# The rows' stage of a graph attention layer: two groups side by side, nine tile slots, another order of row groups

### Which function is being tuned?

```python
h = relu(layernorm(x))                      # x: 4096 x 256, adj: 4096 x 4096 of 0 and 1
type_sum = adj @ h                          # the mask product
attn_a = sigmoid(concat([type_sum, h]) @ Wa.T + ba)
attn_b = sigmoid(concat([type_sum, h]) @ Wb.T + bb)
hh = h @ W_sa
scores = (hh @ a_left)[:, None] + (hh @ a_right)[None, :]
e = where(adj != 0, exp(-leaky_relu(scores, 0.01)), 0)
x_a = (e / (sum(e, axis=1) + 1e-5)) @ hh
x_b = adj @ (h @ W_gcnb) + b_gcnb
out = x + sigmoid(attn_a * x_a + attn_b * x_b)
```

### What does the change do?

All 32 mask tiles of groups 0 and 1 come before the attention, the two groups of a row pair one behind the other. The rows' stage has nine slots: three more lie in memory where `g_lo` lies later, so the first three writes of `g_lo` wait for the last mask tile in each. The three first tiles of g are loaded by the sync queue ahead of the last two mask tiles instead of by ScalarE's queue after the stage. The row groups are taken in the order 2, 3, ..., 7, 0, 1, so the own rows of the first group are row pairs 4 and 5, and their twelve dot products move from pairs 0 to 2 to pairs 4 to 6. The loads of gate rows, biases and weights move from ScalarE's queue into the sync queue. The second group ends at attention pair 3 instead of 5.

```diff
-    LATE = 5
-    FIRST = 2
+    MORE = 3
+    TURN = 2
...
-    ENDS = [-2, 5, 23, 41, 58, 83, 100, 117]
-    CONV = []
-    for q in range(PG):
-        CONV.append((0, q))
-        if q >= LATE:
-            CONV.append((1, q - LATE))
-    BEFORE = list(CONV)
-    for q in range(PG - LATE, PG - LATE + FIRST):
-        BEFORE.append((1, q))
+    ENDS = [-2, 3, 23, 41, 58, 83, 100, 117]
+    BEFORE = [(g, q) for q in range(PG - 2) for g in range(2)] + [(g, q) for g in range(2) for q in (PG - 2, PG - 1)]
     AFTER = [[] for _ in range(NPAIR)]
-    AFTER[1].append((1, PG - 3))
-    AFTER[3].append((1, PG - 2))
-    AFTER[5].append((1, PG - 1))
...
+    def conv_slot(k):
+        if k < SPLIT:
+            return k % (RAW + MORE)
+        if k < SPLIT + MORE:
+            return RAW + k - SPLIT
+        if k in (len(BEFORE) - 2, len(BEFORE) - 1):
+            return RAW + k - (len(BEFORE) - MORE)
+        return k % (RAW // 2)
...
+    def rows_of(g):
+        return (g + TURN) % NG
...
+        pd = ExitStack()
+        raw_more = sbuf(pd, "raw_more", [P, MORE, 2, GW], F32)
+        pd.close()
         g_lo = sbuf(top, "g_lo", [P, RH, 2, GW], F32R)
...
+        def tile(t):
+            slot = SLOT[t][0]
+            return raw[:, slot, :, :] if slot < RAW else raw_more[:, slot - RAW, :, :]
...
             load_x(sp, 0)
-            load_adj(sp, "conv", 0)
             load_x(sp, 1)
-            for k in range(1, len(BEFORE)):
+            for k in range(len(BEFORE)):
+                if k == 6:
+                    sp.dma_start(gate_bc[:, :, :].rearrange("p c f -> p (c f)"), gate_rows.to_broadcast((P, 2 * D))).then_inc(gate_in, 16)
+                    sp.dma_start(bias_bc[:, :], biases.to_broadcast((P, D + 2))).then_inc(bias_in, 16)
+                if k == 12:
+                    sp.dma_start(wraw[:, :, :].rearrange("p c f -> p (c f)"), weights).then_inc(w_in, 16)
+                if k == len(BEFORE) - 2:
+                    for p in range(RAW // 2):
+                        load_adj(sp, "g", p)
                 load_adj(sp, "conv", k)
...
-                    if q - XN < 2:
-                        act.wait_ge(own_done, 8 + 4 * (q - XN))
+                    if q - XN in (2 * TURN, 2 * TURN + 1):
+                        act.wait_ge(own_done, 8 + 4 * (q - XN - 2 * TURN))
...
-                if p == 0:
-                    for i in range(RAW // 2):
-                        load_adj(act, "g", i)
-                else:
+                if p:
                     to_hi(p - 1)
...
                 if p >= RH:
                     dve.wait_ge(attn_done, 2 * (p - RH) + 2)
+                else:
+
+                    dve.wait_ge(conv_done, 2 * max(k for k in range(len(BEFORE)) if conv_slot(k) == RAW + p) + 2)
...
-                if q < 2:
-                    for k in (2 * q, 2 * q + 1):
-                        dots_l(0, xn[:, k, :], k)
-                if q == 1:
+                t = q - 2 * TURN
+                if t in (0, 1):
+                    for k in (2 * t, 2 * t + 1):
+                        dots_l(0, xn[:, (2 * (q - t) + k) % (2 * XN), :], k)
+                if t == 1:
                     dve.wait_ge(gate_in, 16)
-                if q in (1, 2):
-                    for k in (2 * q - 2, 2 * q - 1):
-                        dots_gate(0, xn[:, k, :], k)
-                if q == 2:
+                if t in (1, 2):
+                    for k in (2 * t - 2, 2 * t - 1):
+                        dots_gate(0, xn[:, (2 * (q - t) + k) % (2 * XN), :], k)
+                if t == 2:
                     own_bias(0)
                 dots_r(q)
...
-                if g == 0:
+                if g < 2:
                     pe.wait_ge(xl16_done, q + 1)
```

More of the change, by code:

```diff
@@ L81, in build @@
                 last[i] = t
-        t, i = ("conv", k), (k % RAW if k < SPLIT else k % (RAW // 2))
+        t, i = ("conv", k), conv_slot(k)
         SLOT[t] = (i, SLOT[last[i]][1] + 1 if i in last else 1, last.get(i))
@@ L175, in build @@
         xg_in = sem("xg_in")
-        adj_in = [sem(f"adj_in{i}") for i in range(RAW)]
+        adj_in = [sem(f"adj_in{i}") for i in range(RAW + MORE)]
         l_stored = sem("l_stored")
@@ L258, in load_adj @@
             g, q = CONV[i] if kind == "conv" else (i // PG, i % PG)
-            eng.dma_start(raw[:, slot, :, :].rearrange("p s i -> p (s i)"), adjt[g * PG + q, :, :]).then_inc(adj_in[slot], 16)
+            eng.dma_start(tile((kind, i)).rearrange("p s i -> p (s i)"), adjt[g * PG + q, :, :]).then_inc(adj_in[slot], 16)
         def load_x(eng, q):
@@ L274, in load_xg @@
                     sp.wait_ge(own_done, own_dots(g))
-                sp.dma_start(xg[:, :, :], xb[:, g, :, :]).then_inc(xg_in, 16)
+                sp.dma_start(xg[:, :, :], xb[:, rows_of(g), :, :]).then_inc(xg_in, 16)
             def load_res(g):
@@ L281, in load_res @@
                     sp.wait_ge(out_done, 16 * g)
-                sp.dma_start(xres[:, :, :], xb[:, g, :, :]).then_inc(res_in, 16)
+                sp.dma_start(xres[:, :, :], xb[:, rows_of(g), :, :]).then_inc(res_in, 16)
             def store_out(g):
                 sp.wait_ge(fin_done, g + 1)
-                sp.dma_start(ob[:, g, :, :], xres[:, :, :]).then_inc(out_done, 16)
+                sp.dma_start(ob[:, rows_of(g), :, :], xres[:, :, :]).then_inc(out_done, 16)
             load_x(sp, 0)
-            load_adj(sp, "conv", 0)
             load_x(sp, 1)
-            for k in range(1, len(BEFORE)):
+            for k in range(len(BEFORE)):
[7 more added lines that the diff above has]
+                        load_adj(sp, "g", p)
                 load_adj(sp, "conv", k)
@@ L311, in _ @@
                 sp.wait_ge(fin_done, NG + ib)
-                sp.dma_start(ob[:, NG - 1, ib, :], xres[:, ib, :]).then_inc(out_done, 16)
+                sp.dma_start(ob[:, rows_of(NG - 1), ib, :], xres[:, ib, :]).then_inc(out_done, 16)
             sp.wait_ge(out_done, 16 * (NG - 1 + GB))
@@ L400, in _ @@
                            ACT.Copy).then_inc(abc_done, 1)
-            act.dma_start(gate_bc[:, :, :].rearrange("p c f -> p (c f)"), gate_rows.to_broadcast((P, 2 * D))).then_inc(gate_in, 16)
-            act.dma_start(bias_bc[:, :], biases.to_broadcast((P, D + 2))).then_inc(bias_in, 16)
             def norm(q):
@@ L469, in norm_own @@
                 act.wait_ge(xg_in, 16 * g)
-                b = g * GB + k
+                b = rows_of(g) * GB + k
                 act.activation(xg[:, k, :], xg[:, k, :], ACT.Relu, bias=nmr[:, b:b + 1], scale=rstd[:, b:b + 1]).then_inc(xg_done, 1)
@@ L509, in _ @@
                     to_cap(q - 1)
-                if q == 1:
-                    act.dma_start(wraw[:, :, :].rearrange("p c f -> p (c f)"), weights).then_inc(w_in, 16)
                 if q == 7:
@@ L617, in to_g @@
                 dve.scalar_tensor_tensor(out=g_all[:, p % RG, n % 2, :], in0=e_ps[:, n % 2, :], scalar=cap[:, j:j + 1],
-                                         in1=raw[:, SLOT["g", p][0], n % 2, :], op0=ALU.min, op1=ALU.mult).then_inc(stt_done, 1)
+                                         in1=tile(("g", p))[:, n % 2, :], op0=ALU.min, op1=ALU.mult).then_inc(stt_done, 1)
             def to_lo(p):
@@ L768, in conv @@
                     j = 2 * q + h
-                    m = raw[:, SLOT["conv", k][0], h, :].bitcast(BF16).rearrange("p (i t) -> p i t", t=2)[:, :, 1]
+                    m = tile(("conv", k))[:, h, :].bitcast(BF16).rearrange("p (i t) -> p i t", t=2)[:, :, 1]
                     for f in range(2):
@@ L895 @@
     kc = d // P
-    adjt = np.asarray(adj).reshape(n // GW, GW, n // GW, P, 2, 2).transpose(0, 2, 4, 3, 5, 1).reshape(-1, P, 2 * GW)
+    adjt = np.asarray(adj).reshape(n // GW, GW, n // GW, P, 2, 2).transpose(0, 2, 4, 3, 5, 1)
+    adjt = np.roll(adjt, -2, axis=0).reshape(-1, P, 2 * GW)
     w = np.zeros((kc, P, 2 * d + 2), x.dtype)
```

### What did one profiled run look like?

How to read it: one execution, slowest core, us unless ns; L and a number is a source line. 1 busy time by engine, 2 the same in 40 slices (tenths; PEclk the granted TensorE clock), 3 DMA queues, 4 the chain that set the end, 5 groups by cost and what they waited for, 6 DMA issues and landing times.

```text
span 672.2 us, 8971 instructions
## 1 busy us (share of the span) xinstructions
PE 642.6 (96%) x2967; PEld 435.1 (65%) x3016; DVE 514.3 (77%) x926; ACT 397.1 (59%) x603; POOL 379.9 (57%) x204
## 2 busy tenths in 40 slices
PE   4599899999999999999999999999999999999996
PEld 2144477667676676666667677667666676666785
DVE  3976799767787687858867599797976787566695
ACT  5576658465664645637556476573854565654663
POOL 5555455545465445654466456865485547545494
PEclk9699899999999999999999999999999999999999
DMA  8698965776677766956587555975688667776340
GB/s 331 212 338 307 367 221 191 258 225 215 192 257 266 225 193 221 331 199 201 206 271 276 171 176 187 330 250 187 192 274 274 215 191 238 247 246 193 122 157 32
DMA packets 45982, 154.35 MB, mean 230 GB/s; under 512 B 6256, under 2 KB 6896, under 8 KB 45936
## 3 DMA queue, kind: packets, MB, share of 16 engines
q1 hardware_dynamic: 22464, 79.70, 35.4%
q10 hardware_dynamic: 23472, 74.09, 32.9%
HBM read 149.56 MB, written 4.21 MB: 229 GB/s over the span
## 4 chain that ended last, share of the span: by engine, by line
PE 93%; DMA 3%; DVE 2%; issue 1%; POOL 1%; ACT 1%; ACTq 0%; DVEq 0%
PE attn_ps L792 17%; PE attn_ps L793 17%; PE attn_ps L794 17%; PE conv_ps L776 16%; PE conv_ps L775 14%; PE post_ps L818 2%; PE post_ps L820 2%; PE post_ps L819 2%; PE attn_ps L775 1%; DMA xin<-in_x 1%; PE attn_ps L776 1%; DMA raw<-in_adjt 1%; PE post_ps L862 1%; DMA wst<-in_wsat 1%; DVE junk L584 1%
## 5 line engine op out<-in xcount | busy, mean ns | idle before, releaser
L364 POOL TENSOR_TENSOR esum<-esum,g_all 128x1024 f32<-128x1024 f32 x120 | 295.1, 2459 | 241.5 <-DVE g_lo L624 240.2
L624 DVE TENSOR_TENSOR g_lo<-g_all,g_hi 128x1024 fp32r<-128x1024 f32 x128 | 196.7, 1536 | 81.1 <-ACT g_hi L447 80.6
L447 ACT ACTIVATE g_hi<-g_all 128x1024 fp32r<-128x1024 f32 x128 | 135.2, 1056 | 186.6 <-PE attn_ps L794 174.5
L792 PE MATMUL attn_ps<-g_hi,x_hi 128*128 128x512 f32 x508 | 209.0, 411 | 1.5 <-DVE s_lo L632 1.5
L793 PE MATMUL attn_ps<-g_hi,x_lo 128*128 128x512 f32 x508 | 198.6, 391 | 0.0
L794 PE MATMUL attn_ps<-g_lo,x_hi 128*128 128x512 f32 x508 | 198.4, 390 | 0.0
L617 DVE SCALAR_TENSOR_TENSOR g_all<-e_ps,cap,raw 128x512 f32<-128x512 f32 x256 | 178.9, 739 | 17.8 <-ACT e_ps L440 12.8
L440 ACT ACTIVATE e_ps<-lbc,nr 128x512 f32<-128x512 f32 x256 | 166.0, 678 | 21.3 <-DVE g_all L617 12.6
L776 PE MATMUL conv_ps<-raw,xl 128*128 128x512 bf16 x448 | 174.3, 389 | 3.5
L775 PE MATMUL conv_ps<-raw,xh 128*128 128x512 bf16 x403 | 157.7, 391 | 2.6 <-DMA raw<-in_adjt 2.6
L792 PEld LDWEIGHTS attn_ps<-g_hi,x_hi 128*128 128x128 f32 x508 | 95.4, 188 | 25.1 <-issue 1.9
(11 more groups left out here) (84 smaller groups left out, 474.7 us busy)
## 6 DMA issues: line engine op xcount, KB each, us to landing
raw<-in_adjt SPq DMA_DIRECT2D x128, 512.0 KB, 4.6
raw<-in_adjt ACTq DMA_DIRECT2D x128, 512.0 KB, 3.6
xres<-in_x SPq DMA_DIRECT2D x8, 512.0 KB, 6.5
xin<-in_x ACTq DMA_DIRECT2D x14, 256.0 KB, 6.0
xg<-in_x SPq DMA_DIRECT2D x7, 512.0 KB, 6.8
out<-xres SPq DMA_DIRECT2D x7, 512.0 KB, 3.9
lbc<-l_scratch ACTq DMA_DIRECT2D x8, 256.0 KB, 5.5
wraw<-in_weights ACTq DMA_DIRECT2D x1, 514.0 KB, 6.9
```

The lines of the kernel that those rows point to most:

```text
L364: pool.tensor_tensor(s, s, src, ALU.add).then_inc(esum_done, 1)
L447: act.activation(g_hi[:, p % RH, :, :], g_all[:, p % RG, :, :], ACT.Copy).then_inc(ghi_done, 1)
L624: dve.tensor_tensor(g_lo[:, p % RH, :, :], g_all[:, p % RG, :, :], g_hi[:, p % RH, :, :].bitcast(F32), ALU.subtract).then_inc(glo_done, 1)
L792: pe.matmul(attn_ps[:, f, :], x_hi[:, j, cols], hi, start=(j == 0), stop=False)
```

### How long did it take before?

| what | value |
|---|---|
| median of three runs | 674.5 us |
| profiled execution, its own time | 673.97 us |
| its span | 672.2 us |
| mean granted TensorE clock | 0.988 |
| TensorE matmul busy | 642.6 us (96%) |
| VectorE busy | 514.3 us (77%) |
| ScalarE busy | 397.1 us (59%) |
| GpSimd busy | 379.9 us (57%) |
| chain that ended last | PE 93%, DMA 3%, DVE 2% |
| moved by DMA | 154.35 MB, mean 230 GB/s |

### What happened to the run time?

New time over old: 0.9929, so faster.

The changed kernel takes 669.07 us, the median of four runs (668.2 to 669.23), beside 674.25 us for the kernel before on the same chip. The ratio is 0.9929 with a 95% interval of 0.9912 to 0.9946: 5.2 us faster, less than half of the 12 us that were forecast.

What follows compares the result with a forecast made beforehand. The prediction took TensorE, busy 96% of the span, as the bound: 674.5 - 16.5 (losses before the attention) + 3 (new tile waits) + 1.5 (first attention pairs) = 662.5 us, range 658.5 to 668.

Steps and rivals of the forecast that it cites:

- 16.5 us are lost before the attention, and nearly all can be won: Before the attention, TensorE loses 9.9 us waiting for rows, 2.6 us for a mask tile, 4 us in slow matmuls.
- The twelve dot products make the long wait: In the early row stage, group 0's dot products hold up the fourth pair's norm; moving them helps remove the 7.2 us wait.
- The forecast's other means, two tiles a pair: In the early row stage, two mask tiles per row pair give TensorE 3.6 us of work, covering the remaining short waits.
- 3 us of new waits for mask tiles: Before the attention, about 23.7 MB must load by 67 us, needing about 360 GB/s; TensorE's new tile waits cost 3 us.
- 1.5 us where VectorE is nearly as loaded: The first attention pairs lose three interleaved mask tiles while VectorE is nearly as loaded as TensorE, costing 1.5 us.
- The strongest way to a slower kernel: Mask tiles crowd out row loads, queues reach only 264 GB/s, attention starts some 6 us later: about 680 us; slower 0.07.

### Why the forecast had the direction right and the size wrong

Forecast were 662.5 us (658.5 to 668) from 674.5 us; measured were 669.07 us, outside the range.

**The main cause of the measured outcome.** The kernel is faster because TensorE now has two mask tiles to multiply for every row pair of the early stage, which fills most of its waits for the rows (9.9 us of them before, 3.9 us after). With the tiles put back into the old order and everything else of the change left in, these waits were 10.4 us and the kernel took 674.03 us beside 674.02 us for the kernel before. (That run also has a wait of VectorE of 5.1 us, told below, and the new order by itself was not tried.) The kernel is faster by only 5.2 us because 6.9 us of an 11.8 us lead of TensorE are lost as soon as the attention begins, where VectorE is the slower of the two and was itself only 2.0 us ahead.

**"16.5 us are lost before the attention, and nearly all can be won": near the mark.** Between the first mask tile and the first attention matmul the kernel before took 69.0 us for 29 tiles of 1.81 us, 52.5 us of work: 16.5 us lost, as counted (though 0.45 us of the 9.9 us of waits in that count lay ahead of the first tile). The changed kernel took 63.8 us for 32 tiles, 57.9 us of work: 5.9 us lost, 3.9 us of them waits for the low half of the rows, the rest nearly all half clock behind the first of them (a granted clock of 0.79 from 16 to 24 us, 8 x 0.21 = 1.7 us). It also began 1.25 us sooner. The lead at the attention's start is 11.8 us, where the forecast implied 16.5 less 3, so 13.5 us.

**"The twelve dot products make the long wait": wrong.** With them moved and nothing else changed the kernel took 676.3 us (ratio 1.0024), and the wait of 7.2 us was still 5.8 us. ScalarE takes the exponential of one row pair ahead of the norm of a later one; it waits for VectorE's dot product, and that stands behind statistics which wait for the fifth pair's load. That load stood behind those of gate rows and biases in ScalarE's queue: with these and the weights put back there in the changed kernel, the fifth pair's statistics started at 16.46 us instead of 13.89 us. The forecast's other means, two tiles a pair, is the one without which no gain was left.

**"3 us of new waits for mask tiles": too much, and in the wrong place.** There were none. The queues moved 400 GB/s from 11 to 31 us and 352 GB/s from 31 to 71 us, where 360 had been asked of them. The 3.9 us were waits for rows instead, of which the forecast had counted almost nothing.

**"1.5 us where VectorE is nearly as loaded": the step that failed by its size; it measured 6.9 us.** The stretch from the first attention matmul to the end of group 0's attention took 79.8 us before, with three mask tiles in it; less 5.4 us for them it is 74.4 us. In the changed kernel the same work took 81.3 us. Of the 6.9 us, 4.7 are waits for VectorE (3.5, 0.8 and 0.4 us), and about 1.5 us are half clock: the granted clock was 0.58 for the 3.6 us from 98.4 us on, and 3.6 x 0.42 is 1.5. The last 0.7 us are not attributed. The row of the kernel before that could have warned of the size was the stretch from 90 to 115 us, with VectorE busy 24.80 of 25 us and TensorE 24.85: two engines at par, one of which the change meant to bring there 12 us ahead. They were not brought there together: the second subtraction that makes the low part of the exponentials started on VectorE at 75.08 us instead of 77.11 us, 2.0 us ahead, with TensorE 11.8 us ahead. The forecast named the three interleaved tiles that go, but not what their going leaves: no tile behind any of the first six pairs. Group 2's first comes behind the seventh, as it needs the accumulator that group 1 leaves.

Whether the loss is VectorE's throughput or the place of one operation was tried in three runs. The operation is the low part of group 1's mask sums, for which TensorE waited 3.5 us. With it moved two pairs forward, that wait went and one of 3.1 us for an attention pair's low part came, though VectorE had itself waited 1.71 us for ScalarE ahead of it. With twelve dot products cut short, the operation came 1.66 us sooner and the wait was 0.86 us shorter. With three mask tiles kept back for the first pairs, and group 0's last tiles therefore closer together, the three waits for VectorE behind the attention's start shrank to one of 0.7 us, but 5.2 us of other waits were paid ahead of them, and the kernel took 670.7 us beside 673.7. So the place alone does not explain the loss, and VectorE's load takes part in it. None of the three was faster than the change beyond its interval, so no run shows how much of the 6.9 us a lighter VectorE would give back.

**A tie that the forecast left out.** The three added tile slots lie in the memory of the low part of the exponentials, so VectorE may write there only once TensorE is done with the last mask tile in each. In the changed kernel VectorE never waited for this. With the old tile order and the rest of the change left in, it waited 5.1 us, started its second subtraction at 81.17 us instead of 75.08 us, and the end of group 0's attention came 6.3 us later (5.0 us by the medians of the whole kernel). How much of those 5.0 us is this tie and how much TensorE's own lateness was not measured.

**The strongest way to a slower kernel** had the queues fall back to 264 GB/s. They did not: 264 GB/s was the rate of a stretch in which they were busy for only 0.71 of the time, not their limit; the same stretch of the changed kernel had 400 GB/s. The size given for this case was also loose: 23.7 MB at 264 GB/s are in at 89.8 us, 10.0 us behind the 79.8 us of the kernel before, and less 5.4 us for three tiles moved ahead that is 4.6 us, not 6.

### What carries over to other kernels?

A head start for the busiest engine is worth only what the engines that feed it can follow: ask how far ahead they come themselves, read, in the stretch just behind the repaired one, how full the second engine is, and price the lead against it pair by pair. Work without dependences, here the mask tiles, is what evens out such a stretch; moving it ahead to fill one gap opens the next. And a wait that ends on one engine is not explained by the operations that merely stand before it: moving them alone is a cheap test, and here it took 1.4 us off a wait of 7.2 us and nothing off the time. Buffers laid over others tie their writers to the last reader: in one order of the tiles that cost nothing here, in another 5.1 us.

### What did the runs show of the hardware?

VectorE's subtraction that makes g_lo, the low part of the exponentials, took 1.22 us when GpSimd was idle and 2.38 us when it started under GpSimd's running sum of the exponentials. GpSimd's timeline in the changed kernel:

```profile
76.43 2.40 POOL L381 TENSOR_TENSOR esum<-esum,g_all 128x1024 f32<-128x1024 f32 x1 [1.24 <-DVE g_lo L637]
80.05 2.41 POOL L381 TENSOR_TENSOR esum<-esum,g_all 128x1024 f32<-128x1024 f32 x1 [1.22 <-DVE g_lo L637]
```

and VectorE's:

```profile
77.53 2.38 DVE L637 TENSOR_TENSOR g_lo<-g_all,g_hi 128x1024 fp32r<-128x1024 f32 x1
...
81.16 2.38 DVE L637 TENSOR_TENSOR g_lo<-g_all,g_hi 128x1024 fp32r<-128x1024 f32 x1
```

The sum ends at 78.83 us; 1.22 us later it is 80.05 us, and the subtraction ended at 79.91 us. For the second row of each that gives 83.68 against 83.54 us. So VectorE stood still until the sum was over, rather than running at half speed. The Trainium skill, "SBUF — State Buffer", section "Who interferes with whom", says this: a `tensor_tensor` with both inputs in SBUF contends with GpSimd's reads for a port pair that is locked exclusively. The trace agrees, to 0.14 us in both cases. Here a sum is released by one subtraction and is still running when the next is ready, so for the third and the fourth attention pair VectorE pays about 1.2 us of the 3.6 us a pair. The kernel before has the same overlap. It was not tried what the kernel gains without that overlap.

The clock also fell after shorter gaps than the long one. In the changed kernel a wait of 2.04 us ends at 15.44 us, and the granted clock was 0.50, the 1.2 GHz level, from 17 to 19 us, though TensorE was then busy all the time:

```profile
15.00:17.00 2.00, 1.56 (x6) 0.64 (x7) 2.00 (x4) 1.45 (x3) 1.26 (x2) 0.78 1.06 368
17.00:19.00 2.00, 2.00 (x6) 0.69 (x5) 2.00 (x8) 1.46 (x4) 0.73 (x2) 0.50 0.93 372
```
